# Causal attention in a two-layer block: two exponential buffers, and both projections ahead of their normalizations

### What is the reference?

```python
b, t, e = x.shape            # 8, 2048, 1024
h = 16; s = e // h           # 16 heads of 64
k = (x @ Wk.T).reshape(b, t, h, s)
q = (x @ Wq.T).reshape(b, t, h, s)
v = (x @ Wv.T).reshape(b, t, h, s)
k = _ln(k, kln_w, kln_b)     # normalization over the 64 of a head
q = _ln(q, qln_w, qln_b)
dot = jnp.einsum('bqhs,bkhs->bhqk', q, k) / np.sqrt(s)
dot = jnp.where(causal, -jnp.inf, dot)
attn = jax.nn.softmax(dot, axis=-1)
out = jnp.einsum('bhqk,bkhs->bqhs', attn, v).reshape(b, t, e)
return out @ Wu.T
```

### What does the change do?

A second buffer PT2 takes the exponentials of every other key tile, and the products of tile kt are put behind the scores of tile kt+1 in TensorE's program. The q and the k projections are both issued before either normalization, into banks 0 to 3 of psA. The sums for the variance go to psB, after the means have been read from it. The V projection uses banks 4 and 5 and no longer waits for the additions of the output projection before it.

```diff
@@ -141,6 +141,7 @@
     Kh = [place(f"Kh{h}", [65, T], BF16, A_OFF + 8192 + h * 4096) for h in range(2)]
     Vg = place("Vg", [128, 16, 2, 65], BF16, A_OFF + 16384)
     PT = place("PT", [128, T], BF16, A_OFF + 20608)
+    PT2 = place("PT2", [128, T], BF16, A_OFF + 57856)
     qraw = place("qraw", [128, T], F32, A_OFF + 24704)
     qpb = place("qpb", [128, T], BF16, A_OFF + 32896)
     q2pb = place("q2pb", [128, T], BF16, A_OFF + 36992)
@@ -530,13 +531,13 @@
         E("vector", "memset", Vg[:, :, :, 64:65], 1.0,
           w=(("amm", V("amm")),), s="vms")
         for tt in range(16):
-            b = tt % 2
+            b = 4 + tt % 2
             for dk in range(NCH):
                 E("tensor", "matmul", bank(b)[:, 0:128],
                   xS[:, dk, tt * 128:(tt + 1) * 128], wvb[p][:, dk, :],
                   start=(dk == 0), stop=(dk == NCH - 1),
-                  w=((awl_w, ("vev", max(0, V("vev") - 1)),
-                      ("wad", V("wad"))) if dk == 0 else ()),
+                  w=((awl_w, ("vev", max(0, V("vev") - 1)))
+                     if dk == 0 else ()),
                   s=("vmm" if dk == NCH - 1 else None))
             E("vector", "tensor_copy",
               out=Vg[:, tt, :, 0:64],
@@ -544,24 +545,29 @@
               w=(("vmm", V("vmm")), ("vms", V("vms"))), s="vev")
         mark(f"attn_heads_g{g}")
         mark(f"g{g}_proj")
+        qev_base = V("qev")
         for which in ("q", "k"):
             wbuf = wqb[p] if which == "q" else wkb[p]
+            for nt in range(NT):
+                lo = nt * TS
+                prev_evac = qev_base + nt + 1 - (4 if which == "q" else 0)
+                for dk in range(NCH):
+                    E("tensor", "matmul", bank(nt), wbuf[:, dk, :],
+                      xS[:, dk, lo:lo + TS],
+                      start=(dk == 0), stop=(dk == NCH - 1),
+                      w=((("qev", max(0, prev_evac)), ("vev", V("vev")),
+                          ("aev", V("aev")))
+                         if dk == 0 else ()),
+                      s=("qmm" if dk == NCH - 1 else None))
+        for which in ("q", "k"):
             dst0 = Qh if which == "q" else Kh
             wcol = qlw8 if which == "q" else klwS
             bcol = qlb8 if which == "q" else klbS
+            qmm_t = V("qmm") - (NT if which == "q" else 0)
             for nt in range(NT):
-                b = nt % 2
                 lo = nt * TS
-                for dk in range(NCH):
-                    E("tensor", "matmul", bank(b), wbuf[:, dk, :],
-                      xS[:, dk, lo:lo + TS],
-                      start=(dk == 0), stop=(dk == NCH - 1),
-                      w=((("qev", max(0, V("qev") - 1)), ("vev", V("vev")),
-                          ("aev", V("aev")))
-                         if dk == 0 else ()),
-                      s=("qmm" if dk == NCH - 1 else None))
-                E("scalar", "activation", qraw[:, lo:lo + TS], bank(b),
-                  AF.Copy, w=(("qmm", V("qmm")), ("qcb", V("qcb")),
+                E("scalar", "activation", qraw[:, lo:lo + TS], bank(nt),
+                  AF.Copy, w=(("qmm", qmm_t - NT + nt + 1), ("qcb", V("qcb")),
                               ("hvr", V("hvr"))), s="qev")
             E("scalar", "activation", q2pb, qraw, AF.Square,
               w=(("qev", V("qev")), ("smm", V("smm"))), s="sq2")
@@ -571,18 +577,22 @@
                 lo = nt * TS
                 E("tensor", "matmul", psB[0:2, lo:lo + TS], mskb,
                   qpb[:, lo:lo + TS], start=True, stop=True,
-                  w=((("qcb", V("qcb")), ("sq2", V("sq2")),
+                  w=((("qcb", V("qcb")),
                       ("hvm", V("hvm")), ("lda", lda_t),
-                      ("vev", V("vev")), ("aev", V("aev"))) if nt == 0 else ()))
-                E("tensor", "matmul", psA[0:2, lo:lo + TS], mskb,
-                  q2pb[:, lo:lo + TS], start=True, stop=True,
+                      ("vev", V("vev")), ("aev", V("aev"))) if nt == 0 else ()),
                   s=("smm" if nt == NT - 1 else None))
-            rowS = qraw[0:2, :]
             E("vector", "tensor_scalar_mul", rowT, psB[0:2, :], 1.0 / 64,
               w=(("smm", V("smm")), ("hrs", V("hrs")), ("rlw", V("rlw"))),
               s="hvm")
-            E("vector", "tensor_scalar_mul", rowS, psA[0:2, :], 1.0 / 64,
-              s="hvm")
+            for nt in range(NT):
+                lo = nt * TS
+                E("tensor", "matmul", psB[0:2, lo:lo + TS], mskb,
+                  q2pb[:, lo:lo + TS], start=True, stop=True,
+                  w=((("sq2", V("sq2")), ("hvm", V("hvm"))) if nt == 0 else ()),
+                  s=("smm" if nt == NT - 1 else None))
+            rowS = qraw[0:2, :]
+            E("vector", "tensor_scalar_mul", rowS, psB[0:2, :], 1.0 / 64,
+              w=(("smm", V("smm")),), s="hvm")
             E("vector", "tensor_copy", out=brow_m, in_=rowT,
               w=(("hbc", V("hbc")), ("rlb", V("rlb"))), s="hmw")
             E("vector", "tensor_mul", rowT, rowT, rowT)
@@ -657,68 +667,68 @@
             mark(f"h{g}_{hl}_passB")
             mdl_t = V("mdl")
             expcnt = {0: V("xpb"), 1: V("xpb")}
+            jexp_all = {}
+            ptm_all = {}
+
+            def emit_attn(kt):
+                q0 = kt * 128
+                PTb = PT if kt % 2 == 0 else PT2
+                for j in range(kt // 4, 4):
+                    s0 = max(q0, j * TS)
+                    s1 = (j + 1) * TS
+                    ww = [("xpb", jexp_all[(kt, j)])]
+                    if j == kt // 4:
+                        ww.append(("ptm", ptm_all[kt]))
+                    if kt == 0:
+                        ww.append(("vev", V("vev")))
+                        ww.append(("aev", V("aev")))
+                    E("tensor", "matmul", psB[0:65, s0:s1], Vg[:, kt, hl, :],
+                      PTb[:, s0:s1], start=(kt == 0), stop=(kt == 4 * j + 3),
+                      w=tuple(ww), s=("amm" if j == 3 else None))
+
             for kt in range(16):
                 q0 = kt * 128
                 first_j = kt // 4
                 jlist = list(range(first_j, 4))
+                PTb = PT if kt % 2 == 0 else PT2
                 segs = []
                 if kt < 8:
                     ja = [j for j in jlist if j < 2]
                     jb = [j for j in jlist if j >= 2]
                     if ja:
-                        segs.append((0, max(q0, ja[0] * TS), 1024, None))
-                    segs.append((1, max(q0, jb[0] * TS), 2048, None))
+                        segs.append((0, max(q0, ja[0] * TS), 1024, ja))
+                    segs.append((1, max(q0, jb[0] * TS), 2048, jb))
                 else:
                     grp = kt % 2
                     for j in jlist:
-                        segs.append((grp, max(q0, j * TS), (j + 1) * TS, j))
-                jexp = {}
-                for grp, c0, c1, _ in segs:
-                    base = grp * 1024 - (c0 if kt >= 8 else 0)
-                    for j in [j for j in jlist if c0 <= max(q0, j * TS) < c1]:
+                        segs.append((grp, max(q0, j * TS), (j + 1) * TS, [j]))
+                for grp, c0, c1, js in segs:
+                    for idx, j in enumerate(js):
                         s0 = max(q0, j * TS)
                         s1 = (j + 1) * TS
-                        p0 = (s0 + base) if kt >= 8 else s0 - grp * 1024 + grp * 1024
-                        if kt >= 8:
-                            p0 = grp * 1024 + (s0 - c0)
-                        else:
-                            p0 = s0
+                        p0 = s0 if kt < 8 else grp * 1024 + (s0 - c0)
                         E("tensor", "matmul", psA[:, p0:p0 + (s1 - s0)],
                           Kh[hl][0:65, q0:q0 + 128], Qh[hl][0:65, s0:s1],
                           start=True, stop=True,
                           w=((("mdl", mdl_t), ("xpb", expcnt[grp]),
                               ("qdl", qdl_t), ("kap", V("kap")))
-                             if j == [jj for jj in jlist if c0 <= max(q0, jj * TS) < c1][0]
-                             else ()),
+                             if idx == 0 else ()),
                           s="mB")
-                    if kt >= 8:
-                        s0 = c0
-                        p0 = grp * 1024
-                        E("scalar", "activation", PT[:, s0:c1],
-                          psA[:, p0:p0 + (c1 - s0)], AF.Exp,
-                          w=(("mB", V("mB")),), s="xpb")
-                    else:
-                        E("scalar", "activation", PT[:, c0:c1], psA[:, c0:c1],
-                          AF.Exp, w=(("mB", V("mB")),), s="xpb")
+                    p0 = c0 if kt < 8 else grp * 1024
+                    E("scalar", "activation", PTb[:, c0:c1],
+                      psA[:, p0:p0 + (c1 - c0)], AF.Exp,
+                      w=(("mB", V("mB")),), s="xpb")
                     expcnt[grp] = V("xpb")
-                    for j in [j for j in jlist if c0 <= max(q0, j * TS) < c1]:
```

(23 more changed lines are left out.)

### What does the profiler show before the change?

The page is one execution under the profiler, slowest core; times in us unless marked ns, Lnnn a source line. Parts: engine busy times, 40 slices in busy tenths (PEclk is TensorE's granted clock), DMA queues, the critical chain, the costliest instruction groups (busy, mean ns, idle before and its releaser), DMA issues.

```text
span 9110.8 us, 82336 instructions; the slowest of 8 cores (9090.4 to 9110.8 us)
## 1 busy us (share of the span) xinstructions
PE 5827.6 (64%) x24064; PEld 2465.8 (27%) x24427; DVE 2783.6 (31%) x4267; ACT 1551.2 (17%) x3329; POOL 244.0 (3%) x354
## 2 busy tenths in 40 slices
PE   2222224588988888888898888635545645545545
PEld 1111111343433333333343333211111211111112
DVE  0000003222322222222222222444444344444454
ACT  2333332010110000001011000111211211221111
POOL 0000000000000000000000000000000000000000
PEclk6555555699999999999999999855555555555567
DMA  1000000211112222221111222010000000000012
GB/s 42 0 0 0 1 0 0 37 31 28 27 27 37 38 38 38 38 38 31 28 29 28 35 38 38 1 15 7 3 10 10 4 6 10 8 3 5 0 15 50
DMA packets 149646, 180.84 MB, mean 20 GB/s; under 512 B 61430, under 2 KB 127606, under 8 KB 147190
## 3 DMA queue, kind: packets, MB, share of 16 engines
q0 software_dynamic: 140256, 149.80, 11.2%
q1 hardware_dynamic: 8982, 25.75, 0.9%
HBM read 308.40 MB, written 8.39 MB: 35 GB/s over the span
## 4 chain that ended last, share of the span: by engine, by line
PE 46%; DMA 16%; DVE 14%; ACT 11%; issue 10%; another core or an unknown queue 2%; DVEq 1%; ACTq 1%; POOLq 0%; SPq 0%; POOL 0%; PEldq 0%
PE psA L887 41%; DMA w1b<-w 8%; DMA w2b<-w 7%; ACT tanh_bf L887 6%; PE psB L887 5%; DVE mcols L887 4%; ACT PT L887 2%; DVE xA L887 1%; DVE qraw L887 1%; DVE mtmp L887 1%; DVE Qpair L887 1%; DVE rowT L887 1%; DVE mcol L887 1%; DVE xB L887 1%
## 5 line engine op out<-in xcount | busy, mean ns | idle before, releaser
L887 PE MATMUL psA<-xS,w1b 128*128 128x512 bf16 x8027 | 1803.7, 384 | 321.0 <-DMA w1b<-w 312.1
L887 PE MATMUL psA<-hbuf,w2b 128*128 128x512 bf16 x8028 | 1789.3, 381 | 122.1 <-DVE hbuf L887 73.5
L887 PEld LDWEIGHTS psA<-xS,w1b 128*128 128x128 bf16 x8192 | 804.8, 99 | 1305.7 <-issue 374.4
L887 PEld LDWEIGHTS psA<-hbuf,w2b 128*128 128x128 bf16 x8192 | 799.9, 98 | 1111.5 <-issue 173.4
L887 PE MATMUL psA<-tanh_bf,AT_s 128*128 128x1 bf16 x2047 | 333.7, 163 | 1046.8 <-ACT tanh_bf L887 1046.8
L887 DVE TENSOR_SCALAR hbuf<-psA,b1c 128x512 bf16<-128x512 f32 x512 | 384.6, 751 | 1724.6 <-PE psA L887 1671.4
L887 ACT ACTIVATE tanh_bf<-psA,c_f 128x1 bf16<-128x1 f32 x2047 | 539.7, 264 | 838.5 <-PE psA L887 838.5
L887 ACT ACTIVATE hbuf<-psA,b1c 128x512 bf16<-128x512 f32 x512 | 351.9, 687 | 1586.9 <-PE psA L887 1560.7
L887 ACT ACTIVATE PT<-psA 128x512 bf16<-128x512 f32 (+3 forms) x448 | 308.6, 689 | 1300.0 <-PE psA L887 1292.7
L887 PEld LDWEIGHTS psA<-tanh_bf,AT_s 128*128 128x128 bf16 x2047 | 212.7, 104 | 1168.4 <-issue 1168.4
L887 PE MATMUL psB<-PT,Vg 128*65 128x512 bf16 (+3 forms) x640 | 308.0, 554 | 218.7 <-DVE PT L887 136.8
(11 more groups left out here) (152 smaller groups left out, 3737.1 us busy)
## 6 DMA issues: line engine op xcount, KB each, us to landing
w1b<-w POOLq DMA_DIRECT2D x128, 512.0 KB, 5.4
w2b<-w POOLq DMA_DIRECT2D x128, 512.0 KB, 5.3
xA<-xT SPq DMA_DIRECT2D x8, 1024.0 KB, 17.2
out<-ost SPq DMA_DIRECT2D x8, 1024.0 KB, 12.2
Qh<-Qpair SPq DMA_DIRECT2D x16, 256.0 KB, 3.5
Kh<-Qpair SPq DMA_DIRECT2D x16, 256.0 KB, 3.4
wqb<-WqT POOLq DMA_DIRECT2D x16, 128.0 KB, 3.3
wkb<-WkT POOLq DMA_DIRECT2D x16, 128.0 KB, 3.2
```

The costliest lines, as they stand in the source:

```text
L887: ins = getattr(eng_obj, method)(*args, **kw)
```

### How long did it take before?

| | before |
| --- | --- |
| time, median of 2 runs | 9230.13 us (9204.08 to 9256.18) |
| time of the profiled execution | 9112.3 us |
| its span (slowest core, core 2) | 9110.8 us |
| TensorE matmul busy | 5827.6 us (64%) |
| VectorE busy | 2783.6 us (31%) |
| ScalarE busy | 1551.2 us (17%) |
| eight stretches of 320 us in the attention (5960 to 8520 us), PE busy in each | 167.41 to 172.87 us |
| granted TensorE clock in these stretches | 0.54 to 0.55 |
| exponentials into PT, all heads | 308.6 us (448, mean 689 ns) |
| products psB<-PT,Vg, all heads | 308.0 us (640, mean 554 ns) |
| scores psA<-Qh,Kh, all heads | 290.0 us (640, mean 553 ns) |

### What happened to the run time?

The edit saved 3.7% of the run time.

| | before | after |
| --- | --- | --- |
| time, median | 9294.93 us (10 runs) | 8858.3 us (11 runs) |
| lowest | 9107.38 us | 8769.73 us |
| time of the profiled execution | 9112.3 us | 8774.06 us |
| its span | 9110.8 us | 8772.5 us |

The ratio of after to before is 0.9633, 95% interval 0.9567 to 0.9700. Some executions of both kernels ran with a lower clock on part of the chip, and the ratio leaves them out, so it is not the quotient of the medians. In the two profiled executions the span fell by 338.3 us.

A forecast was written before the change was run, and what follows sets the result against it. In attention's second pass PE and ACT were taken to alternate, neither full; overlapped, PE would bound tiles 0 to 7. 200 us there plus 70 us from the projections made 270, 9230 to 8960 us, range 8840 to 9050.

The forecast's parts named there:

- main term: Attention's second pass: score matmuls and products fill each other's waits, about 12.4 us per head, 16 heads, 200 us.
- The pass at the lower clock: Second pass at clock 0.50: tiles 0 to 7 bound by PE, 22.5 instead of 30.9 us; tiles 8 to 15, 14 instead of 18.0.
- the forecast's second window: Second pass, tiles 8 to 15: taken as 18.0 us before and put at 14 after, one exponential per tile exposed in tiles 8 to 11.
- The clock was taken to stay at 0.50: Denser second pass: granted clock stays at 0.50, since the output projection holds PE busy 27.46 of 27.5 us without a rise.
- up to 100 us: Second pass: if the clock did rise, ACT would bound the pass and up to 100 us more would go.
- The gain from the projections: Projections and statistics: 9 us in each of 8 groups, 70 us.
- hide under q's normalization: The k projection, 8.12 us on the chain, moves ahead of q's normalization and hides under it: about 8 us per group.
- the rest: Split statistics, and the V projection no longer waiting for the last addition: some 1 us more per group.
- The strongest way to end slower: Projections' clock falls to 0.50, q and k's 8.12 us double, pass two gains nothing: about 9330 us; chance of slower 0.02.

### Why was the prediction right, and which terms were mis-sized?

**Direction and main term.** The forecast was 270 us less, 9230 to 8960 us, with 8840 to 9050 as its range; measured were 8858.3 us and a ratio of 0.9633 (0.9567 to 0.9700), so 3.0 to 4.3% less against a forecast of 2.9%: the way was right and the gain sized too small. That the median lies inside the range is in part luck. Of the eleven runs after, three lie in it, four below and four above, and the forecast started from 9230 us where the lowest run before took 9107.38: the profiled executions, 9112.3 and 8774.06 us, are 338 us apart. The main cause of the gain is the order of TensorE's program in the second pass: with the products of a key tile behind the scores of the next, the 16 second passes fell from 895.1 to 618.8 us, 276.3 of the attention's 319.0. It is shown by runs: the half of the change with the new order and its buffer took 266.5 us off the attention by itself, the half with the projections 41.5. With both exponential buffers in place and the old order, the passes were back at 894.5 us, with 219.0 us of PE waiting ahead of products, against 218.7 before and 17.0 in the kernel after; the second buffer alone is worth nothing. The new order with one buffer was not run.

**The pass at the lower clock was mis-sized by 2 us a head.** The forecast took 12.4 us a head (30.9 + 18.0 us before, 22.5 + 14 after). A run whose clock stayed at 0.50, with products fed from 65 of 128 partitions and all else alike, took 37.2 us a head, near the 36.5 forecast, and 22.9 and 14.4 us in its two stretches. So the reasoning held: at the lower clock PE bounds tiles 0 to 7, busy for 21.6 of the 22.9 us. The error lay in the time before: the forecast's second window ended at 6472.40 us, but the last product of that head ended at 6475.73, so a pass took 51.8 us on average and not 48.9. At the lower clock the new order is worth 14.5 us a head, 232 us and not 200.

**The clock was taken to stay at 0.50, and rose.** The forecast argued that the output projection keeps PE busy for 27.46 of 27.5 us without a rise. It does so after too, but it was no precedent for this pass: its matmuls are fed from 64 partitions, the products from 128. In the denser second pass, with products from 128 partitions, the mean granted clock was 0.66 over the 128 passes of the 8 cores, and the passes with 0.60 took 35.5 us, those with 0.70 took 33.9. With products from 64 or 65 partitions, the same instructions in the same order, it stayed at 0.50 in every pass. The Trainium skill, "TensorE: Matmul & The Clock Gate", Part 1, says that the gate follows how busy PE has been lately. The 27.46 us of the output projection at 0.50, with PE busy throughout, do not bear that out if busy time alone is meant; and passes of the same order and the same columns, which differed only in the partitions that the products were fed from, differed here in their clock. What the rise was worth is smaller than the forecast's "up to 100 us": 37.2 to 34.6 us a head, 43 us, because part of each pass still runs at 0.50 and because at the upper level exponentials and their waits are the bound.

**The gain from the projections was over-sized by 30 us.** The forecast let the k projection hide under q's normalization for 8 us a group, 70 us in all with the rest. That part of it held: from the matmuls that spread q's normalization factors to k's first sums (those that k's mean and variance are made from) took 18.1 us a group before and 10.4 after, 7.7 less (here and below, means of the 8 groups on the slowest core). What the forecast put at nothing is where the k matmuls went: the change issues them ahead of q's sums, and TensorE ran them in that order. In the trace after, q's input to its sums was ready at 6252.1 us, and the sums ran at 6256.7, behind the last k matmul; from the first q matmul to q's first sums took 13.9 us a group where it had taken 10.4, 3.5 more. The stretch from k's first sums to the first pass, which now makes its sums in two trips, took 1.1 us more, and that from q's sums to the spreading 0.2 less. So the stage fell by 3.3 us a group, 26.5 us in all. The V and output projections fell by 6.1 and 7.7, which makes 40 us; the output projection's share is the wait for the last addition (7.2 us before, none after), that of the V projection was not isolated. With the k matmuls put behind q's sums, the stage fell by 3.1 us more on the cores of one die, to 75.0 us: the sums came 4.04 us earlier, and 0.84 of that went again to a second set of sums at the lower clock.

**Sum.** Forecast: 200 for the pass, 70 for the projections. Measured: 232 for the order at the lower clock, 43 for the clock, 40 for the projections, and some 4 us in the other stages and in rounding. Two terms sized too small (by 32 and 43) and one too large (by 30) left the forecast 49 us short of the attention's 319. The strongest way to end slower, a fall of the clock in the projections, did not come about: the 64 q and k matmuls of the group shown took 13.97 us at a granted clock of 1.00, 0.218 each (512 columns take 0.427 us at 0.50).

### What carries over to other kernels?

Where an in-order engine runs A, waits for another engine, and runs B on the result, put the next A ahead of B, and give the tile between them a second buffer, as was done here; read the gain to expect from the engine's idle time ahead of B (218.7 us here, for a gain of 232 at the same clock), and check that its windows run to the last instruction of the stage. The same order decides what hiding costs: a block of matmuls issued ahead of a short step on the chain delays that step. Here moving the k matmuls gained 7.7 us a group where they had stood and cost 3.5 where they went; issued behind the short step, they cost less. A denser stretch can also raise TensorE's clock (0.50 to 0.66 here, 43 us), so look for a precedent that feeds as many partitions as the stretch in question, not merely one that is as busy.

### What did the runs show of the hardware that was not expected?

With PE busy throughout, matmuls fed from 64 partitions (the output projection, 27.46 us) ran at 0.50; second passes whose products were fed from 64 or 65 partitions stayed at 0.50 in 128 of 128 passes of either run, and with 128 partitions the clock rose in every pass (0.59 to 0.70). Products fed from 64 partitions between scores fed from 65 cost 0.12 to 0.14 us more at the turns shown than products fed from 65 or 128 (1.84 against 1.71 us for 2048 columns at 0.50): 39.78 us a pass against 37.24, and 16 x 2.54 = 41 us of the kernel, for one partition less. Matmuls fed from 64 partitions are not slower by themselves: in the output projection 512 columns took 27.46 / 64 = 0.429 us, against 0.427 with 128 partitions at the same clock. Why the alternation costs time stays open.
